# A two-layer recurrent block on eight cores: compact 64- and 32-wide blocks, convolution taps read from PSUM, a new order of layer 0, and expert products moved to the last head

## The chip, the cores and the metric

One Trainium2 chip, eight cores. Each core runs the same program on one of the eight sequences of the batch (1024 tokens, 128 channels); the cores exchange nothing. The metric is the device time in microseconds of the slowest core for one launch.

## The reference

Layer 0 is a short recurrent mixer (key, value and receptance projections of token-shifted inputs, a decayed running sum, a layer norm, an output projection) gated by a feed-forward block with 4-bit block quantisation. Layer 1, where most of the time goes, is a gated delta rule over 8 heads of 128 channels, gated by a choice of one of four experts:

```python
q = short_conv(x @ Wq.T, wq_conv); k = short_conv(x @ Wk.T, wk_conv); v = short_conv(x @ Wv.T, wv_conv)  # 4 taps, silu
q = scale ** 2 * _rmsn(q, EPS_QK); k = scale * _rmsn(k, EPS_QK)
g = -jnp.exp(A_log)[None, None, :, None] * jax.nn.softplus(a_logits + dt_bias)
beta = jax.nn.sigmoid(x @ Wb.T)
def step(S, inputs):                       # over the 1024 tokens
    q_t, k_t, v_t, g_t, b_t = inputs
    S = S * jnp.exp(g_t)[..., None]
    kv = jnp.einsum('bhd,bhdv->bhv', k_t, S)
    delta = b_t[..., None] * (v_t - kv)
    S = S + k_t[..., None] * delta[:, :, None, :]
    return (S, jnp.einsum('bhd,bhdv->bhv', q_t, S))
out = _rmsn(out, EPS_NORM) * o_norm_w * jax.nn.sigmoid(gate)
# experts: gelu(x @ W1[e] + b1[e]) @ W2[e] + b2[e], the one of the largest gate logit
x = x + attention * silu(experts)
```

All arithmetic is float32.

## The kernel before

`layer0` (line 1040 on) runs first, in two halves of 512 tokens; every engine has its own list of steps at the end of its block. On VectorE `round_hidden(g)` is the quantisation of the hidden values, `norm1`, `residual` and `norm2` the later stages; on TensorE `gate_up`, `turn_hidden`, `project_down`, `project_out`, `center1`, `center2`.

`l1_attention` treats each head's 1024 tokens as 8 chunks (`CH`) of 128. Within a chunk the delta rule is solved in blocks: `L` steps compute products of keys with keys and of keys with queries for blocks whose size doubles with the level (0 to 6), with the decays multiplied into `kq` and `ks` in place by GpSimd between two levels (lines 972 and 975; line 980 combines decays). Masked copies on VectorE (`level_copy`, line 735) put them into `akk` and `aqk`. `X` and `G` steps build the inverse level by level in `gm` (product with `akk`, mask into `xb`, product with the transposed inverse `gmt`, subtraction), `Y` steps transpose `gm` into `gmt` (line 871; Y5 on TensorE). `C` steps carry the state over the chunks: for chunk c `r` (key by state), `d` (inverse by the remainder), `s` (new state), each a round trip TensorE to VectorE (`rt`, `st`) or ScalarE (`dl`). `O`, `N`, `R`, `W` form, normalise, gate and project the output. `P` steps are the projections of the next head (`a` decay, `k`, `q`, `v`, `g` gate), `T` steps the taps of the short convolution on VectorE (line 788) from `raw`, which ScalarE copies from PSUM (line 629). `M` steps sum squares over channels. `E`, `D` and `Sq` are elementwise passes over 1024 columns; GpSimd has four of them (lines 933, 936, 942, 946). `I` and `J` set up diagonals and masks. `V` and `K` transpose values and keys.

The order is written out by hand. Each engine has a list `TURN` for the turn of one head, with steps of the head before it (C, O, N, R, W), its own, and of the head behind it (P, T, M, D, E, L0); `FILL` precedes the first turn and holds the experts' products of the first 512 tokens and half of those of the second (24 units `u`, `d`, in pairs with ScalarE's `v`), and `DRAIN` follows the last turn and holds the other 8 units. Every engine executes its list strictly in order; semaphores connect them. The expert units are one 512-column matmul each for `u` and `d`. In the trace one float32 matmul is two MATMUL instructions.

PSUM has eight banks: `b_x` (0, 1: projections, X products and, in half of bank 1, the sums), `b_l` (2, 3: L products), `b_g` (4, 5: G products), `b_o` (6, 7: outputs, state chain in 6, transposes).

```python
def halves(level):
    h = 1 << level
    return h, T // (2 * h)
EARLY_EXPERTS = GROUPS * E1 - 2          # 6 of 8 expert products in FILL
b_x = bank[0:2]; b_l = bank[2:4]; b_g = bank[4:6]; b_c, b_m = b_o = bank[6:8]
```

Of the kernel before, what the change touches and what calls it, by code (L numbers as in the profile page):

```python
# [4 lines left out]
F32 = mybir.dt.float32  # L5
U32 = mybir.dt.uint32
# [12 lines left out]
ITEMS = H1  # L19

# [28 lines left out]

def each(ap, n):  # L50

    return ap.unsqueeze(2).to_broadcast([P, ap.shape[1], n])
# [5 lines left out]
AHEAD_STEPS = ("L0a", "L0b")  # L58
# [3 lines left out]
EARLY_EXPERTS = GROUPS * E1 - 2  # L62
EARLY_UNITS = EARLY_EXPERTS * F1

# [7 lines left out]
class Counters:  # L72
# [18 lines left out]
    def start(self, eng):  # L91
# [23 lines left out]

TURN = {
    "pe": """C0d C0s C1r Pa C1d L1a C1s L1b C2r X1a C2d C2s X1b C3r G1a G1b C3d Pk C3s L2a C4r L2b C4d
        X2a C4s X2b C5r G2a G2b C5d Pq C5s L3a C6r L3b C6d X3a X3b C6s Va G3a L4a C7r G3b C7d Vb Pv L4b
        X4a Pg X4b Oa Ob G4a Na L5a G4b L5b X5a X5b Nb G5a M0 G5b L6a L6b M1 Y5a M2 L0a M3 X6a X6b Y5b
        Wa G6a M4 Wb Ka G6b Kb L0b""".split(),  # L120
    "act": """C0d e3 H C1d Ba C2d Ue Ul C3d Pk C4d F Sv C5d Pq C6d Va C7d Vb Pv Sk Pg Oa Ob e1 Na Z e2
        Sq Nb Q Y5a Y5b I Ka Kb""".split(),
    "dve": """X0a C0s X0b C1r G0a G0b Y0a L1a C1s C2r L1b Y0b X1a C2s X1b C3r G1a E G1b C3s C4r L2a Y1a
        L2b Y1b C4s X2a X2b C5r G2a Y2a G2b T01 C5s Y2b C6r L3a L3b T02 X3a X3b C6s T03 G3a C7r L4a Y3a
        T11 G3b L4b Y3b T12 X4a X4b T13 L5a G4a G4b Y4a L5b Y4b X5a X5b D Ra G5a G5b T21 L6a L6b T22 Rb
        L0a M3 X6a X6b Wa T23 M4 Wb G6a G6b L0b""".split(),
    "pool": """L1a L1b E L2a L2b L3a L3b L4a L4b Oa Ob L5a L5b Sq D L6a L6b L0a J L0b""".split(),
}
FILL = {
    "pe": """Pa u0 u1 u2 b Pk l0 d0 u3 u4 d1 d2 d3 d4 u5 u6 u7 Pq u8 l1 Pv d5 d6 u9 d7 d8 u10 u11 u12 d9  # L130
        u13 u14 u15 d10 d11 l2 M0 M1 u16 u17 u18 l3 d12 d13 d14 d15 d16 u19 d17 d18 d19 M2 M3 u20 u21 M4
        u22 d20 u23 d21 d22 d23 x L0a L0b""".split(),
    "act": """Ba Ue Ul b v0 v1 Pk v2 v3 v4 F v5 v6 v7 m0 Pq v8 m1 Pv w0 w1 v9 v10 v11 v12 Sk Sq Z v13 Q
        v14 v15 m2 m3 w2 w3 v16 v17 v18 v19 v20 v21 v22 v23 w4 w5 I x""".split(),
    "dve": """E b T01 T02 T03 T11 T12 T13 s0 M3 T21 T22 T23 M4 D x L0a L0b""".split(),
    "pool": """E Sq D J x L0a L0b""".split(),
}

DRAIN = {
    "pe": """z l4 C0d u24 C0s u25 C1r u26 u27 C1d C1s d24 C2r d25 C2d C2s l5 C3r u28 C3d C3s u29 C4r d26  # L140
        d27 C4d u30 C4s d28 C5r l6 C5d u31 C5s d29 C6r d30 C6d l7 C6s d31 C7r C7d Oa Ob Na Nb Wa Wb""".split(),
    "act": """z y0 C0d v24 C1d v25 m4 v26 C2d v27 m5 C3d v28 C4d v29 C5d m6 v30 v31 C6d w6 w7 m7 C7d Oa
        Ob y1 e1 Na Nb""".split(),
    "dve": """z C0s C1r C1s C2r C2s C3r C3s C4r C4s C5r C5s C6r C6s C7r s1 y0 y1 Ra Rb Wa Wb""".split(),
    "pool": """Oa Ob""".split(),
}

def l1_attention(nc, xn, s_acc, y_out, beta, square, masks_a, masks_x, packs, e, x1, out):
# [9 lines left out]
    ones_mean, ident, next_row = square[:, 0:P], square[:, P:2 * P], square[:, P - 1:2 * P - 1]  # L158

    with ExitStack() as ctx:  # L160
# [3 lines left out]
        raw = sb("raw", [2, 3 + T])  # L164
# [10 lines left out]
        mg = sb("mg", [T // 2])  # L175
# [43 lines left out]
        down_late, l_late = (b_g[1], b_x[0]), b_x[1]  # L219
# [12 lines left out]
        evac = sem("evac", 8)  # L232
        gproj = sem("gproj", 2)
        gact = sem("gact", 2)
        absz = sem("absz", 2)
# [7 lines left out]
        tap0 = sem("tap0", 6)  # L243
# [5 lines left out]
        sums = sem("sums", 1)  # L249
        stat = sem("stat", 5)  # L250
# [4 lines left out]
        ginit = sem("ginit", CH)  # L255
# [5 lines left out]
        kcopy = sem("kcopy", 2 * LEVELS)  # L261
        qcopy = sem("qcopy", 2 * LEVELS)
# [3 lines left out]
        xprod = sem("xprod", 2 * LEVELS - 2)  # L266
        xcopy = sem("xcopy", 2 * LEVELS)
        gprod = sem("gprod", 2 * LEVELS - 2)
        gsub = sem("gsub", 2 * LEVELS - 2)
        bturn = sem("bturn", 2 * BLOCK_LEVELS)  # L270
        gturn = sem("gturn", 2)
        tcopy = sem("tcopy", 2)
        tlast = sem("tlast", 2)
# [25 lines left out]
        def turns(engine, step):  # L299

            def steps(i, p, before=True, behind=True, own=True):
                for s in TURN[engine]:
                    if s[0] in "CONRW":
                        if before:
                            step(s, i - 1, 1 - p)
                    elif s in ("Pg", "Sv") or s[0] in "LXGYKVHe" and s not in AHEAD_STEPS:
                        if own:
                            step(s, i, p)
                    elif behind:
                        step(s, i + 1, 1 - p)  # L310
# [6 lines left out]
            steps(ITEMS - 1, 1, behind=False)  # L317
            for s in DRAIN[engine]:
                step(s, ITEMS - 1, 1)

# [14 lines left out]
        def _(sp):  # L335
            counters.start(sp)
            sp.wait_ge(oprod, upto(oprod, ITEMS - 2))
            sp.wait_ge(oq2, upto(oq2, ITEMS - 2))
            first_late = EARLY_EXPERTS % E1
            sp.dma_start(w1_late.rearrange("p (e k) -> p e k", k=F1 * P),  # L340
                         e["w1_in"][:, first_late:]).then_inc(late_in, 16)
            sp.dma_start(w2_late.rearrange("p (e f k) -> p e f k", f=F1, k=P),
                         e["w2_in"][:, first_late:]).then_inc(late_in, 16)
# [16 lines left out]
        def _(pe):  # L360
            def mm(out, lhsT, rhs, start=True, stop=True):
                return nc.tensor.matmul(out, lhsT, rhs, start=start, stop=stop)  # L362
# [7 lines left out]
            def experts(s, n):  # L370
# [5 lines left out]
                if s == "d":  # L376
                    pe.wait_ge(e_gelu, n + 1)
                    if f == 0:
                        after(pe, e_out, n // F1 - 1)
# [1264 lines left out]
```

## Time and profile before

| | us |
|---|---|
| time, median of 2 runs (771.55 to 778.41) | 774.98 |
| the profiled execution | 746.77 |
| its span, slowest core (all: 742.5 to 745.0) | 745.0 |
| TensorE busy in the span | 633.1 |
| VectorE busy | 519.5 |
| ScalarE busy | 414.9 |
| GpSimd busy | 401.5 |
| granted clock of TensorE, mean | 0.93 |

The profile is one execution on the slowest core. The two timed runs are 3.3 and 4.2% above it; stages are read from it, and their shares carry over, while the level of the timed runs is higher. Busy times of TensorE contain pipelined ends. Idle time of an engine that is not the bottleneck costs nothing.

### The profile page before, as it was taken

How to read it: one execution, taken by the hardware profiler on the slowest of the kernel's cores; microseconds unless marked ns; L12 is line 12 of the kernel's file. 1: busy time of each engine (PE TensorE's matmuls, PEld its weight loads, DVE VectorE, ACT ScalarE, POOL GpSimd, SP SyncE). 2: the span in 40 equal slices, each digit the busy share in tenths (PEclk: the TensorE clock that was granted, in tenths of full speed). 3: DMA queues.
4: the chain of work that ended last, by engine and by line, in shares of the span. 5: the costliest groups of instructions: out<-in, count | busy, mean ns of one | idle time of the engine just before them, and what ended most of it. 6: DMA issues, size and time to landing. Idle time of an engine off the chain costs nothing.

```text
span 745.0 us, 13888 instructions; the slowest of 8 cores (742.5 to 745.0 us)
## 1 busy us (share of the span) xinstructions
PE 633.1 (85%) x5299; PEld 464.6 (62%) x5299; DVE 519.5 (70%) x972; ACT 414.9 (56%) x705; POOL 401.5 (54%) x353
## 2 busy tenths in 40 slices
PE   1766649997898998899889989988998899799994
PEld 0323314444677778677767777786777677687652
DVE  6873613247895869786788778697867887775527
ACT  2253449946653755658456737556584567325444
POOL 0000013117985868685777677686858776655201
PEclk9997769999996998999899989989998999799997
DMA  8500000000000000000000000000000000001000
GB/s 244 198 0 1 0 0 1 0 0 2 2 1 1 1 2 2 1 2 1 2 1 2 2 0 2 2 1 1 3 1 1 1 2 2 0 2 41 32 1 29
DMA packets 5058, 10.95 MB, mean 15 GB/s; under 512 B 448, under 2 KB 2432, under 8 KB 4608
## 3 DMA queue, kind: packets, MB, share of 16 engines
q1 hardware_dynamic: 4992, 10.06, 4.2%
q8 instruction: 43, 0.70, 0.4%
q14 instruction: 23, 0.19, 0.1%
HBM read 9.53 MB, written 0.52 MB: 13 GB/s over the span
## 4 chain that ended last, share of the span: by engine, by line
PE 48%; POOL 10%; issue 10%; DVE 9%; ACT 8%; DVEq 0%; POOLq 0%; SPq 0%; ACTq 0%
PE bank L362 45%; POOL kq L942 3%; POOL al L936 2%; POOL ar L946 2%; POOL al L933 2%; ACT L600 2%; DVE aqk L735 2%; PE bank L367 2%; DVE ks L788 2%; DVE aw L776 1%; PE bank L514 1%; DVE xb L838 1%; DVE xb L845 1%; ACT at L655 1%; ACT aw L663 1%
## 5 line engine op out<-in xcount | busy, mean ns | idle before, releaser
L972 POOL TENSOR_TENSOR kq<-kq,dec 128x512 f32<-128x512 f32 x96 | 128.6, 1339 | 63.0 <-PE bank L362 62.4
L362 PE MATMUL bank<-kq,ks 128*128 128x128 f32 x896 | 122.9, 283 | 14.6 <-POOL kq L942 11.0
L362 PEld LDWEIGHTS bank<-kq,ks 128*128 128x128 f32 x896 | 112.2, 195 | 25.9 <-issue 21.9
L735 DVE COPY_PREDICATED akk<-masks,bank 128x256 f32<-128x256 uint32 x112 | 57.7, 517 | 60.3 <-PE bank L362 60.1
L362 PE MATMUL bank<-xn,packs 128*128 128x512 f32 x160 | 80.9, 627 | 7.0 <-SPq L95 4.5
L362 PE MATMUL bank<-gm,akk 64*64 64x64 f32 (+1 forms) x1408 | 81.8, 240 | 2.4 <-issue 1.4
L362 PEld LDWEIGHTS bank<-gm,akk 64*64 64x64 f32 (+1 forms) x1408 | 70.4, 150 | 17.1 <-issue 9.6
L975 POOL TENSOR_TENSOR ks<-ks,dec 128x256 f32<-128x256 f32 x96 | 79.9, 832 | 0.0
L693 ACT ACTIVATE dl<-bank 128x128 f32<-128x128 f32 x64 | 17.6, 276 | 86.0 <-PE bank L362 86.0
L735 DVE COPY_PREDICATED aqk<-masks,bank 128x256 f32<-128x256 uint32 x112 | 57.2, 511 | 0.0
L871 DVE STREAM_TRANSPOSE gmt<-gm 128x512 f32<-128x512 f32 x80 | 56.2, 703 | 0.3
L362 PE MATMUL bank<-xb,gmt 64*64 64x64 f32 x1280 | 51.3, 223 | 1.4 <-DVE xb L845 0.7
L960 POOL TENSOR_TENSOR o<-o,q 128x512 f32<-128x512 f32 x16 | 21.1, 1318 | 55.6 <-ACT o L698 55.6
L362 PEld LDWEIGHTS bank<-xb,gmt 64*64 64x64 f32 x1280 | 42.4, 134 | 13.8 <-DVE xb L845 9.1
L362 PEld LDWEIGHTS bank<-xn,packs 128*128 128x128 f32 x160 | 27.6, 195 | 32.1 <-issue 16.9
L920 POOL MEMSET akk<- 128x2048 f32 x1 | 1.8, 1805 | 84.9 <-POOLq L1042 84.9
L845 DVE TENSOR_TENSOR xb<-bank,masks 128x256 f32<-128x256 f32 x96 | 39.4, 411 | 11.7 <-issue 5.9
L788 DVE SCALAR_TENSOR_TENSOR cv<-raw,packs,cv 128x1024 f32<-128x1024 f32 x24 | 46.1, 1920 | 0.1
L704 ACT ACTIVATE gmt<-bank 128x256 f32<-128x256 f32 x16 | 6.0, 377 | 65.8 <-PE bank L514 65.8
L946 POOL TENSOR_TENSOR ar<-cq,ks 128x1024 f32<-128x1024 f32 x8 | 22.1, 2763 | 37.0 <-ACT cq L676 37.0
L788 DVE SCALAR_TENSOR_TENSOR ks<-raw,packs,ks 128x1024 f32<-128x1024 f32 x24 | 34.8, 1448 | 3.8 <-ACT raw L629 3.8
L362 PE MATMUL bank<-st,kq 128*128 128x128 f32 x112 | 24.2, 298 | 13.0 <-DVE st L881 12.2
(251 smaller groups left out, 1467.4 us busy)
## 6 DMA issues: line engine op xcount, KB each, us to landing
packs<-in_packs SPq DMA_DIRECT2D x1, 2104.0 KB, 17.2
z_wab<-in_wab SPq DMA_DIRECT2D x1, 1152.0 KB, 10.3
kst<-in_w SPq DMA_DIRECT2D x1, 1024.0 KB, 15.0
vs<-in_w SPq DMA_DIRECT2D x1, 1024.0 KB, 16.2
kq<-in_w SPq DMA_DIRECT2D x2, 512.0 KB, 5.7
z_x_tok<-in_x SPq DMA_DIRECT2D x2, 256.0 KB, 5.5
z_x_chan<-in_x_t SPq DMA_DIRECT2D x1, 512.0 KB, 8.4
q<-in_wg SPq DMA_DIRECT2D x2, 256.0 KB, 10.8
```

The costliest lines, as they stand in the source:

```text
L362: return nc.tensor.matmul(out, lhsT, rhs, start=start, stop=stop)
L367: last = nc.tensor.transpose(chunk(out, g), chunk(src, 4 * half + g), ident)
L693: A(dl[:, c, :], b_c[:, 0:P], ACT.Copy).then_inc(dcopy, 1)
L735: return V.copy_predicated(dst, mask.bitcast(U32), src)
L788: V.scalar_tensor_tensor(dst, src, w, dst, ALU.mult, ALU.add).then_inc(conv, 1)
L845: V.tensor_tensor(first(x, l), b_x[half][:, 0:256].rearrange("p (n t) -> p n t", t=h), mask, ALU.mult).then_inc(xcopy, 1)
L871: V.transpose(gmt[:, p, cols(half)], gm[:, cols(half)]).then_inc(bturn, 1)
L942: G.tensor_tensor(kq[:, p, 1, :], cq[:], al[:], ALU.mult).then_inc(qqd, 1)
L946: G.tensor_tensor(ar[:], cq[:], ks[:, p, :], ALU.mult).then_inc(qk, 1)
L960: G.tensor_tensor(o2[:, cols(half)], o2[:, cols(half)], q2[:, p, cols(half)], ALU.add).then_inc(oq2, 1)
L972: G.tensor_tensor(x, x, ahead[:, part].unsqueeze(1).unsqueeze(3).to_broadcast([P, 2, n // 2, h]), ALU.mult).then_inc(lup, 1)
L975: G.tensor_tensor(x, x, each(behind[:, part], h), ALU.mult).then_inc(lup, 1)
```

## The change

- **Compact blocks.** `akk`, `gm`, and new `gmc` and `aqc` hold only the two 64x64 diagonal blocks of each chunk, side by side in 64 columns; full 128-wide `gmt` and `aqk` are filled once per head (steps `Eg`, `Eq`, on VectorE). X, G and Y steps handle all 8 chunks at once, no longer in halves. `X` uses bank 4, `G` bank 5. Copies of key products and of X products out of PSUM are plain copies on ScalarE with no mask; VectorE's masked copies set the G result. Level 6 is one 64x64 block.
- **Tiles.** For levels 0 to 4 each L product of a 128-chunk is split into four products of 32 keys with 32 tokens (128 rows, 32 columns of the array, placed by `tile_position`), and each X and G product into four on the diagonal 32x32 tiles. Level 5 uses 64-wide tiles, and its G step adds a transposed product which replaces the transposes of Y5 on TensorE.
- **Sums** (`M0`, `M2`): four matmuls each of 256 columns in column strips of 32, then a VectorE transpose.
- **Taps from PSUM.** Banks 0 and 1 are one tensor `wide` of 1024 columns. ScalarE copies once with the last tap's weight; `raw` and its copies are gone; VectorE's taps read `wide`, shifted, and the next projection waits for the third tap.
- **GpSimd to VectorE.** The passes of `E` (two), `Dq` and `Sq` go to VectorE; the diagonal of `gm` goes from ScalarE (`I`) to GpSimd's `J`.
- **Tables.** Loads of ScalarE's function tables are written into its lists (`e`, `h`).
- **Order.** New lists; the last turn and the drain are one list `LAST`. `EARLY_EXPERTS` is 4: 16 of the 32 units are in `LAST`, with weights loaded again by five DMAs.
- **Layer 0.** All `gate_up` and `multiply` steps of the second half come ahead of `round_hidden` of the first; ScalarE's table switches follow.

```diff
-EARLY_EXPERTS = GROUPS * E1 - 2
+EARLY_EXPERTS = E1
+NARROW_UNITS = EARLY_UNITS + 2 * F1
-    "pe": """C0d C0s C1r Pa C1d L1a C1s L1b C2r X1a C2d C2s X1b C3r G1a G1b C3d Pk C3s L2a C4r L2b C4d
-        X2a C4s X2b C5r G2a G2b C5d Pq C5s L3a C6r L3b C6d X3a X3b C6s Va G3a L4a C7r G3b C7d Vb Pv L4b
-        X4a Pg X4b Oa Ob G4a Na L5a G4b L5b X5a X5b Nb G5a M0 G5b L6a L6b M1 Y5a M2 L0a M3 X6a X6b Y5b
-        Wa G6a M4 Wb Ka G6b Kb L0b""".split(),
+    "pe": """L1a -C0d -C0s L1b -C1r +Pa -C1d Va -C1s -C2r X1 -C2d L2a -C2s -C3r +Pk G1 -C3d L2b L3a -C3s -C4r
+        -C4d -C4s L3b -C5r X2 -C5d Vb -C5s +Pq -C6r L4a -C6d G2 -C6s L4b -C7r L5a -C7d X3 Pg -Oa -Ob
+        G3 +Pv L5b X4 L6a G4 L6b -Na X5 -Nb G5 +M0 +L0a +M2 +L0b -Wa -Wb X6 Ka Kb G6 +M4""".split(),
...
+    "dve": """-C0s -C1r G0 Y0 L0 -C1s -C2r L1 -C2s -C3r +E -C3s G1 -C4r +T01 -C4s +T02 -C5r +T03 L2 Y1 -C5s -C6r
+        L3 -C6s G2 -C7r +T11 Y2 +T12 +T13 L4 +D G3 +Sq Y3 +T21 L5 +T22 G4 +T23 Y4 L6a L6b +Dq -Ra
+        -Rb G5 -Wa Y5 -Wb +M3 Eg +M4 Eq""".split(),
+    "pool": """L1a L1b L2a L2b L3a L3b L4a L4b L5a -Oa -Ob L5b L6a L6b +L0a +L0b +J""".split(),
...
# L on TensorE
+                        if l < SMALL_LEVELS:
+                            for n, q in enumerate(EIGHTHS):
+                                v = c * 32 + n % 2 * 16
+                                out = b_l[l % 2][q, :].rearrange("p (two v) -> p two v", two=2)[:, :, v:v + 16]
+                                rhs = kq[:, p, :, c * P + q.start:c * P + q.stop].rearrange(
+                                    "p two (n t) -> p two n t", t=2 * h)[:, :, :, h:2 * h]
+                                last = mm(out, ks[:, p, c * P + q.start:c * P + q.stop], rhs,
+                                          tile_position=(0, q.start))
# X on TensorE
+                        if l < SMALL_LEVELS:
+                            for n, q in enumerate(EIGHTHS):
+                                v, w = c * 32 + n % 2 * 16, c * 64 + n % 2 * 32
+                                last = mm(b_inv[q, v:v + 16], akk[q, l % 2, w:w + 32], first(gm[q, w:w + 32], l),
+                                          tile_position=(q.start, q.start))
# sums
+                    for j in range(4):
+                        last = mm(b_x[1][32 * j:32 * j + 32, k * P:(k + 2) * P], ones_mean[:, 0:32], src[:, :, j, :],
+                                  tile_position=(0, 32 * j))
# ScalarE
-                        A(dst[:, cols(half)], b_x[half][:], ACT.Copy, scale=w).then_inc(tap0, 1)
-                        A(raw[:, t % 2, 3 + half * HALF:3 + (half + 1) * HALF], b_x[half][:],
-                          ACT.Copy).then_inc(evac, 1)
+                    A(dst, wide[:], ACT.Copy, scale=w).then_inc(tap0, 1)
+                        A(second(akk[:, l % 2, :], l), packed(b_l[l % 2][:, 0:256], l), ACT.Copy,
+                          scale=-1.0).then_inc(kcopy, 1)
+                        A(xb[:, 0:256], b_inv[:, 0:256], ACT.Copy).then_inc(xcopy, 1)
# VectorE
-                    src, dst = raw[:, t % 2, tap:tap + T], (ks[:, p, :], cq[:], cv[:])[t]
+                    src, dst = wide[:, 0:T - n], (ks[:, p, n:], cq[:, n:], cv[:, n:])[t]
+                    V.copy_predicated(in_chunks(first(gm[:], l), l), mask(by_row, l),
+                                      in_chunks(packed(b_back[:, 0:256], l), l)).then_inc(gset, 1)
# layer 0, VectorE
             multiply(0, 3)
+            multiply(1, 0)
+            multiply(1, 1)
+            multiply(1, 2)
+            multiply(1, 3)
             round_hidden(0, n=4)
             norm1(0)
-            multiply(1, 0)
-            multiply(1, 1)
+            round_hidden(1, n=5)
+            norm1(1)
             residual(0)
...
```

## Rows read from the trace of the kernel before

**Rows 1.** Head of the page.
```profile
span 745.0 us, 13888 instructions; the slowest of 8 cores (742.5 to 745.0 us)
```

**Rows 2.** Busy time by stretch: length, then each engine's busy us (instructions), TensorE's clock, DMA.
```profile
37.00:110.27 73.27, 42.60 (x101) 19.20 (x99) 35.23 (x44) 32.38 (x47) 2.16 (x2) 0.78 0.00 0
110.27:171.85 61.58, 60.22 (x170) 29.03 (x170) 20.81 (x26) 44.18 (x63) 15.06 (x8) 0.96 0.00 1
171.85:235.42 63.57, 55.20 (x561) 46.24 (x560) 48.55 (x86) 36.25 (x65) 52.42 (x45) 0.89 0.01 2
...
381.71:449.81 68.10, 62.84 (x626) 50.61 (x625) 54.93 (x106) 41.96 (x72) 49.57 (x44) 0.95 0.01 2
...
646.26:699.00 52.74, 48.03 (x556) 40.40 (x556) 37.17 (x87) 18.44 (x37) 29.15 (x35) 0.97 0.08 27
699.00:745.00 46.00, 33.29 (x122) 17.89 (x122) 19.78 (x34) 22.09 (x37) 3.33 (x2) 0.91 0.03 12
```

**Rows 3.** Order of time on VectorE in layer 0, with the idle time before.
```profile
72.31 0.69 DVE L1514 TENSOR_TENSOR z_sg<-z_s,z_g 128x512 f32<-128x512 f32 x1 [11.98 <-ACT z_g L1343]
```

**Rows 4.** Waits of TensorE in one turn: us, times, longest.
```profile
PE bank L362 <- POOL kq L942: 1.8, 1, 1.8
PE bank L362 <- DVE st L881: 1.7, 1, 1.7
```

**Rows 5.** Busy time by stretch around a fall of the clock.
```profile
426.00:428.00 2.00, 0.18 (x2) 0.12 (x3) 2.00 (x4) 0.76 (x2) 2.00 (x2) 1.00 0.00 0
...
430.00:432.00 2.00, 2.00 (x10) 1.93 (x10) 1.97 (x5) 0.00 (x0) 2.00 (x2) 0.50 0.00 0
```

**Rows 6.** Order of time on TensorE: start, length, operation, tile, count.
```profile
385.32 1.88 PE L362 MATMUL bank<-xn,packs 128*128 128x512 f32 x4
387.04 0.38 PE L362 MATMUL bank<-dl,kst 128*128 128x128 f32 x2
387.26 1.06 PE L362 MATMUL bank<-kq,ks 128*128 128x128 f32 x8
388.15 0.39 PE L362 MATMUL bank<-st,kq 128*128 128x128 f32 x2
...
389.59 0.68 PE L362 MATMUL bank<-gm,akk 64*64 64x64 f32 x16
390.20 0.49 PE L362 MATMUL bank<-dl,kst 128*128 128x128 f32 x2
...
397.85 1.15 PE L362 MATMUL bank<-gm,akk 64*64 64x64 f32 x32
398.93 0.49 PE L362 MATMUL bank<-dl,kst 128*128 128x128 f32 x2
...
423.87 0.95 PE L362 MATMUL bank<-square,at 128*128 128x1 f32 x8
424.68 0.63 PE L514 MATMUL bank<-square,gm 128*128 128x128 f32 x4
```

**Rows 7.** Matmuls in flight (x) in stretches of 20 ns inside an X step.
```profile
380.91:380.93 0.02, 0.02 (x4) 1.00 0.00 0
...
380.97:380.99 0.02, 0.02 (x6) 1.00 0.00 0
```

**Rows 8.** Groups of one turn by line and form: busy us, mean ns.
```profile
L942 POOL TENSOR_TENSOR kq<-cq,al 128x1024 f32<-128x1024 f32 x1 | 3.3, 3338 | 0.0
...
L933 POOL TENSOR_TENSOR al<-al,aw 128x1024 f32<-128x1024 f32 x1 | 2.4, 2357 | 2.5 <-DVE aw L776 2.5
...
L735 DVE COPY_PREDICATED akk<-masks,bank 128x256 f32<-128x256 uint32 x15 | 8.0, 532 | 6.8 <-PE bank L362 6.8
...
L788 DVE SCALAR_TENSOR_TENSOR cq<-raw,packs,cq 128x1024 f32<-128x1024 f32 x3 | 3.8, 1251 | 0.0
...
L704 ACT ACTIVATE gmt<-bank 128x256 f32<-128x256 f32 x2 | 0.7, 374 | 8.2 <-PE bank L514 8.2
```

**Rows 9.** DMA issues of the page: tile, count, size, us to landing.
```profile
kq<-in_w SPq DMA_DIRECT2D x2, 512.0 KB, 5.7
```

More of the change, by code:

```diff
@@ L299, in turns, with steps @@
         def turns(engine, step):
-            def steps(i, p, before=True, behind=True, own=True):
+            def steps(i, p, before=True, behind=True):
                 for s in TURN[engine]:
-                    if s[0] in "CONRW":
+                    if s[0] == "-":
                         if before:
[L305 to L310, printed above, removed]
+                            step(s[1:], i - 1, 1 - p)
+                    elif s[0] == "+":
+                        if behind:
+                            step(s[1:], i + 1, 1 - p)
+                    else:
+                        step(s, i, p)
             for s in FILL[engine]:
@@ L316, in turns @@
                 steps(2 * j + 2, 0)
-            steps(ITEMS - 1, 1, behind=False)
-            for s in DRAIN[engine]:
-                step(s, ITEMS - 1, 1)
+            for s in LAST[engine]:
+                if s[0] == "-":
+                    step(s[1:], ITEMS - 2, 0)
+                else:
+                    step(s, ITEMS - 1, 1)
         def is_last(i, n=1):
@@ L474, in step @@
                 if s[0] == "X":
-                    l, half = level(s)
-                    pe.wait_ge(gsub, upto(gsub, i, 2 * l - 1 + half))
-                    if l in (1, 2, 3, 4) and not is_last(i):
-                        pe.wait_ge(evac, upto(evac, i + 1, 2 * l - 1 + half))
-                    if l == 6 and half and not is_last(i):
-                        pe.wait_ge(stat, upto(stat, i + 1, 2))
-                    pe.wait_ge(kcopy, upto(kcopy, i, 2 * l + half + 1))
-                    for g in range(4):
-                        c = 4 * half + g
-                        for q in ((slice(0, 64), slice(64, P)) if l < LEVELS - 1 else (slice(0, P),)):
-                            last = mm(b_x[half][q, g * 64:(g + 1) * 64], chunk(akk[q, p, :], c)[:, q],
-                                      first(chunk(gm[q], c), l))
@@ L499, in step @@
-                    for g in range(4):
-                        c = 4 * half + g
-                        if l < LEVELS - 1:
-                            for q in (slice(0, 64), slice(64, P)):
-                                last = mm(b_g[half][q, g * 64:(g + 1) * 64], chunk(gmt[q, p, :], c)[:, q],
-                                          first(chunk(xb[q, l % 2, :], c), l))
-                        else:
-                            last = mm(b_g[half][:, g * 64:(g + 1) * 64], chunk(xb[:, 2, :], c),
-                                      second(chunk(gmt[:, p, :], c), l))
@@ L625, in step @@
                         act.wait_ge(vtr, upto(vtr, i - 1))
[L626 to L637 removed]
+                    act.wait_ge(proj, upto(proj, i, 2 * t + 4))
```

567 lines of the change are left out of this document (327 added, 240 removed).

## Prediction

> **What bounds the kernel now.** I read the page's head first (a span of 745.0 us [rows 1]), then a table of stretches, then the waits of TensorE, then its order of time in one turn. A mean over stages proves little, so the stretches are what to look at [rows 2]: layer 0 from 37 to 110.27 us, the fill (experts of the first half and the preparation of head 0) to 171.85, the first turn to 235.42, six turns of one head each, the last turn from 646.26 to 699, and the drain. A steady turn lasts 68.1 us, and TensorE is busy 62.8 of them against 54.9 for VectorE, 49.6 for GpSimd and 42.0 for ScalarE. In the fill TensorE is busy 60.2 of 61.6 us. So both stages are TensorE's. Layer 0 is not: TensorE works 42.6 of 73.3 us there and VectorE 35.2, so it is a chain of waits; VectorE stood 12 us ahead of its first residual [rows 3].
>
> What is not work in a turn? TensorE waits 1.8 us for GpSimd's last key/query product and 1.7 us for the first state copy of a head [rows 4]. Its granted clock is full for most of the turn, but just after the first of these gaps (0.18 us busy in 2 us) it is at the lower level, 1.2 instead of 2.4 GHz [rows 5]. The turn's mean of 0.95 [rows 2] means a tenth of the turn at the lower level, 6.8 us, which costs 3.4 us.
>
> **What one instruction of TensorE costs.** The trace has two instructions for one float32 matmul. From start to start in the order of time [rows 6]: four of 512 columns take 1.72 us, 0.43 each; eight of 128 columns on 128-wide weights 0.89 us, 0.111 each; eight of one single column on 128-wide weights 0.81 us, 0.101 each, so that is the price of loading 128 columns of weights. The 64x64 steps take 0.61 us for 16 and 1.08 us for 32: 0.029 us for each more, and 0.14 us that is paid once. A load of 64 columns should cost half of 0.101, 0.05 us; they come at 0.029 each, so two go on at the same time. Narrow stretches show it: the matmuls in flight go from four to six within 60 ns, and not one by one [rows 7]. So the two quadrants of a chunk run side by side, and a pair costs about 0.059 us, its load plus 8 ns.
>
> **TensorE's work in a turn, before.** Key/query products (L): 112 x 0.111 = 12.4 us. Inverse products (X and G), levels 1 to 5: 320 x 0.029 = 9.3. Level 6: 32 on 128-wide weights, 0.101 each, 3.2. The transposes of Y5: 8 x 0.11 = 0.9. The sums M: 32 x 0.101 = 3.2. A trip from 128-wide to 64-wide tiles and back costs the 0.14 us that a step pays once, and I estimate about as much for the step behind it, 0.3 in all; there are some 17 such trips in the list, 5.1. Together 34.1 of the 62.8 us. The rest (projections, state chain, outputs, the clock) is left as it is.
>
> **After.** L, levels 0 to 4: 64 instructions a level in place of 16, each with 32 columns of weights (0.101/4 = 0.025, with some overhead 0.027) and 32 moving columns. They use all 128 rows and differ only in the column strip. The trace has no such case: bounds are one after another, 320 x 0.027 = 8.6 us, and four at a time, 2.2. I take the upper one, as in the 64x64 pairs both the rows and the columns differ. Level 5, 32 with 64-wide weights, 1.9; level 6, 16 x 0.111 = 1.8. L: 12.3 (5 at best). X and G, levels 1 to 4: eight steps of 64 instructions on the diagonal 32x32 tiles. Here rows and columns differ as in the pairs, so four should go at a time: 16 groups x (0.025 + 0.008) = 0.53 us a step, 4.2 in all; one at a time at 0.029 it would be 14.8. Level 5: 64 x 0.029 = 1.9, the added transposed product (which replaces a VectorE transpose) 0.7, level 6 on 64-wide weights 32 x 0.059 = 1.9. X and G: 8.7. M: 16 instructions of 256 columns, 3.4 one after another, 0.9 four at a time, I take 1.3. Trips between tile shapes: L now makes them too, about 22 x 0.3 = 6.6. Together 28.9: 5.2 us less than before, and with the wide bounds between 13 less and 6 more.
>
> By the Trainium skill, "TensorE: Matmul & The Clock Gate", Part 3, a weight load overlaps matmuls in flight only when their row groups differ. By it L would stay at 12.3 us and X and G fall to 8.7, which is the sum above; no row here shows the L case.
>
> **The other engines.** GpSimd hands its four passes over 1024 columns (2.4 to 3.3 us each, 10.9 in all) to VectorE, where such a pass costs 1.25 us, as its taps for the queries do [rows 8]: 49.6 becomes about 38 us. VectorE gives up 29 masked copies of 256 columns (0.53 each, 15.2) and some 37 passes and transposes of 256 or 512 columns in the X, G and Y steps (0.4 to 0.7 each, 20.8), and gets 6 masked copies, 2 small ones, the G steps, 5 transposes and four copies back into full blocks (about 13.3), the four passes (5.0) and one transpose for the sums (0.7). Taps read from PSUM cost what the uncontended ones cost, 1.25 us [rows 8], 2.8 less; below, 1.1 us, one column a cycle at the rate of the masked copies, would save 1.4 more; above, two of the masked copies' slowed rate, 2.1 us for 1024 columns, would cost 7 more. 54.9 becomes 37, at most 45. ScalarE loses six raw copies, eight diagonal copies, three table loads of seven and the cost of split passes (about 11.5), and gets 15 copies at 0.37 [rows 8], 5.6: 42 becomes 36. None of the three reaches 60 us, so these moves cost nothing as long as the turn stays TensorE's. What the taps do cost is a place in the queue: banks 0 and 1 now hold a projection until its third tap, so the next projection waits for them. Projection, copy and three taps take 1.8 + 1.2 + 3.8 us, three times 20 us in a turn of 60, and the list puts 15 us between two of them, so this is covered; state steps that come behind a tap on VectorE may wait up to 1.2 us each.
>
> A turn: 68.1 - 5.2 (work) - 1.8 (GpSimd no longer stands between the queries and level 6) - 2.5 (most of the clock's loss goes with that gap) + 1.5 (the state chain, eight steps of three round trips, now has less work in between to hide it) = 60 us. Six turns: -48.
>
> First turn: 63.6 us with GpSimd busy 52.4 and a clock of 0.89 [rows 2], 7 us lost to the clock. GpSimd drops by 11, TensorE by 5: -14.
>
> Fill: eight units (two matmuls of 512 columns) leave it, 32 x 0.43 = 13.8 us of the engine that sets it. Behind them stands the choice of the experts, which earlier had other units beside it, 2 us: -12.
>
> Last turn and drain, 98.7 us: the eight units come here. In them TensorE is idle 4.7 + 12.7 us, most of it in the tail, which stays. +13.8, of which some 3 go into gaps, and -5.2 for the tiles: +5. Their five DMAs, three before, are issued behind the last squares and statistics of head 7, with nothing else in SyncE's queue; a load of 512 KB lands in 5.7 us [rows 9], and the first late unit stands at least 20 us behind, so they are covered. Without that cover they would cost 6 us.
>
> Layer 0: all products of the second half come ahead of the rounding of the first, so VectorE does not stand at the residual, and ScalarE keeps one table. The idle stretch of 12 us is what can be won, twice at most, nothing at least. I take 9: -9.
>
> Sum: 745 - 48 - 14 - 12 + 5 - 9 = 667 us of span. The profiled execution took 746.8 us, 1.8 more than its span: 669, a factor of 0.896. The two timed runs lie at 771.6 and 778.4, 3.3 to 4.2% above the profiled execution. On their footing the factor gives 694. I can't tell on which the new kernel will be measured, and put 682 between.
>
> **Rivals.** (a) *The small tiles go one at a time.* X and G then take 14.8 in place of 4.2 us: +10.6 a turn, over 7.5 turns +79, 748 us, no change. The pairs speak against it [rows 7]. The Trainium skill, "TensorE: Matmul & The Clock Gate", Part 1, has a floor of about 25 ns from start to start however few columns; by it a step takes 1.6 us, +8.6 a turn, 733 us. In rows 7 two matmuls start within one 20 ns stretch, which speaks against a floor across tiles. Chance 8%. (b) *Column strips overlap too.* L falls to 5 us and M to 0.9: -7.7 on TensorE, but then the state chain (24 round trips of 0.95 us) and the level chain set the turn, and about 4 are left: -30, 639 us. Nothing in the trace speaks against it. 15%. (c) *Latency sets the turn.* VectorE's long taps and passes stand ahead of state steps, and each of eight waits half a pass: +4 a turn, 697 us. For it: VectorE's queue is as strict as before and gets four more long passes. 12%. (d) *The clock.* With 32-wide tiles most of the array is empty at a time, and with shorter work the gaps grow. Where the clock is at its lower level, work takes twice the time [rows 5]. If half of TensorE's 55 us in each turn ran at it, a turn would cost 24 more, 7.5 turns 180, less what is hidden behind chains: about 820, slower. It decides from 10 us a turn at the lower level beyond today's 6.8 on (then 745). Against it: with 320 instructions on 64x64 tiles, half the array each, the mean of a turn is 0.95 today [rows 2]. 7%. (e) The forecast, 58%.
>
> **How the numbers follow.** (e), (b) and (c) make 85% and reach from 639 on the profile's footing to 697 x 1.038 = 724 on the other; the range 640 to 728 takes them with the bounds of the taps. About 2% either way is what a measurement of this kernel can tell. All three are faster; (a) is the same, with a part of the clock case; (d) is slower: 0.85, 0.08, 0.07.
>
> **What would show it.** A turn near 60 us; an X or G step of levels 1 to 4 near 0.5 us; an L level near 1.7 (or 0.5, rival b); VectorE near 40 us a turn; no wait of TensorE for a GpSimd product of queries; a granted clock of 0.95 or more in a turn; layer 0 ending near 101 and the first turn starting near 150. I am wrong if X or G takes over 1.2 us a step, if the clock of a turn falls below 0.85, or if TensorE's waits in a turn go over 10 us.

## The result and the profile after

Timed beside the kernel before, the changed kernel takes 625.8 us (median of 12 runs, 614 to 636) against 764.5 (10 runs). The ratio is 0.825, with a 95% interval of 0.821 to 0.828. Both medians mix executions in which every core keeps its clock (about 617 and 748 us) with longer ones in which some cores run part of the way at a lower clock, and the ratio is taken from the former. The forecast was 682 with a range from 640 to 728: the sign was right, the size was not, and the time lies below the range. The profiled execution took 617.7 us, with a span of 616.0 against 745.0 [rows 1] and 667 forecast.

Head and busy time of the page:

```profile
span 616.0 us, 21735 instructions; the slowest of 8 cores (607.5 to 616.0 us)
PE 520.6 (85%) x9459; PEld 340.3 (55%) x9459; DVE 408.3 (66%) x667; ACT 369.8 (60%) x630; POOL 300.5 (49%) x333
```

Busy time by stretch, with the columns of [rows 2] and its stages in the same order: layer 0, fill, first turn, one steady turn, last turn, drain.

```profile
37.00:97.78 60.78, 39.23 (x101) 17.82 (x99) 36.02 (x43) 29.25 (x45) 1.23 (x2) 0.87 0.00 0
97.78:147.79 50.01, 44.72 (x187) 20.98 (x187) 28.09 (x30) 38.27 (x47) 8.95 (x9) 0.94 0.00 0
147.79:194.51 46.72, 36.62 (x1099) 25.42 (x1098) 35.39 (x47) 27.70 (x46) 36.59 (x43) 0.86 0.02 4
...
302.00:353.27 51.27, 47.78 (x1147) 34.19 (x1144) 40.09 (x67) 35.32 (x64) 37.51 (x41) 0.97 0.01 3
...
509.91:571.37 61.46, 56.43 (x1047) 40.30 (x1046) 20.86 (x45) 31.50 (x58) 25.94 (x33) 0.70 0.13 41
571.37:616.00 44.63, 37.15 (x150) 20.04 (x148) 18.10 (x33) 22.12 (x39) 2.53 (x2) 0.95 0.03 12
```

Against [rows 2], with the forecast in brackets: layer 0 ends 12.5 us earlier (9), the fill is 11.6 us shorter (12), the first turn 16.9 (14). The six steady turns, from 194.51 to 509.91, take 315.4 us where they took 410.8: 95.4 less, where I had put 48. Last turn and drain are 7.4 us longer (5). Of the 51 us between the forecast span of 667 and the measured 616, 47 lie in one term, the steady turn: 52.6 us on average and 51.3 in the turn shown, not 60.

What TensorE still waits for in such a turn, against [rows 4] (us, times, longest). GpSimd's 1.8 us is gone, as forecast; 3.0 of the 3.5 us that are left wait for copies of the state chain.

```profile
PE bank L395 <- DVE st L998: 1.6, 3, 0.7
PE bank L395 <- ACT dl L796: 1.0, 3, 0.4
PE bank L395 <- issue: 0.4, 1, 0.4
PE bank L395 <- DVE rt L991: 0.4, 1, 0.4
```

TensorE's order of time in the same turn, against [rows 6]; the cost of a step is the distance to the next start.

```profile
309.43 0.76 PE L395 MATMUL bank<-kq,ks 128*32 128x32 f32 x64
310.12 0.49 PE L395 MATMUL bank<-dl,kst 128*128 128x128 f32 x2
...
319.57 0.46 PE L395 MATMUL bank<-kq,ks 128*32 128x32 f32 x32
320.02 0.49 PE L395 MATMUL bank<-rt,gmt 128*128 128x128 f32 x2
...
322.44 0.69 PE L395 MATMUL bank<-kq,ks 128*64 128x64 f32 x16
323.06 0.49 PE L395 MATMUL bank<-rt,gmt 128*128 128x128 f32 x2
323.48 0.73 PE L395 MATMUL bank<-gm,akk 32*32 32x16 f32 x64
324.13 1.13 PE L395 MATMUL bank<-xn,packs 128*128 128x512 f32 x2
```

Half an L level (32 instructions on 128*32 tiles) takes 0.45 us, where eight on 128*128 took 0.89 [rows 6]. An X step on the diagonal 32*32 tiles takes 0.65 us for 64 instructions: 16 groups of four at 32 ns, and 0.14 once. That is the forecast step (0.53, and the trip). An L step is built in the same way: two halves that follow each other (64 instructions) take 0.69 us, so the second 32 cost 0.24, which is eight groups of four strips at 30 ns, and 0.21 is paid once.

The idle stretch of VectorE ahead of the residual in layer 0, 11.98 us in [rows 3], is now 6.0, which is 6 of the 12.5 us; over the whole stage VectorE's idle time falls from 38.0 [rows 2] to 24.8 us.

```profile
DVE z_sg L1618 <- ACT z_g L1447: 6.0, 1, 6.0
```

### The profile page after: what moved, and what is told of

It is laid out like the page before. It is cut to its first block, busy times and chain, and to the rows that moved or that the text cites. A ratio compares the mean times of both kernels' runs of the same rounds, so it can differ in the third digit from the quotient of the medians.

```text
span 616.0 us, 21735 instructions; the slowest of 8 cores (607.5 to 616.0 us)
## 1 busy us (share of the span) xinstructions
PE 520.6 (85%) x9459; PEld 340.3 (55%) x9459; DVE 408.3 (66%) x667; ACT 369.8 (60%) x630; POOL 300.5 (49%) x333
## 4 chain that ended last, share of the span: by engine, by line
PE 54%; ACT 10%; issue 8%; DVE 8%; POOL 3%; DVEq 0%; SPq 0%; ACTq 0%; POOLq 0%
PE bank L395 40%; PE wide L395 12%; PE bank L400 2%; ACT L683 1%; POOL kq L1075 1%; DVE st L998 1%; ACT at L690 1%; DVE al L874 1%; DVE aw L871 1%; ACT aw L766 1%; ACT dl L796 1%; POOL ks L1078 1%; ACT cq L779 1%; ACT osb L803 1%; ACT at L758 1%
## 5 line engine op out<-in xcount | busy, mean ns | idle before, releaser
L1075 POOL TENSOR_TENSOR kq<-kq,dec 128x512 f32<-128x512 f32 x96 | 115.0, 1198 | 70.6 <-PE bank L395 68.1
L395 PE MATMUL bank<-kq,ks 128*32 128x32 f32 (+2 forms) x2944 | 67.2, 212 | 9.5 <-POOL ks L1078 7.2
L395 PE MATMUL wide<-xn,packs 128*128 128x512 f32 x128 | 70.7, 679 | 3.6 <-SPq L109 3.6
L395 PEld LDWEIGHTS bank<-kq,ks 128*32 128x32 f32 (+1 forms) x2944 | 55.3, 122 | 27.2 <-issue 10.8
L395 PEld LDWEIGHTS bank<-gm,akk 32*32 32x32 f32 (+1 forms) x2432 | 39.1, 119 | 16.9 <-issue 9.5
L395 PE MATMUL bank<-gm,akk 32*32 32x16 f32 (+2 forms) x2432 | 44.5, 193 | 2.0 <-issue 1.5
L395 PEld LDWEIGHTS bank<-xb,gmc 32*32 32x32 f32 (+1 forms) x2304 | 29.5, 113 | 18.6 <-issue 10.4
L395 PE MATMUL bank<-xb,gmc 32*32 32x16 f32 (+1 forms) x2304 | 33.8, 188 | 3.0 <-issue 2.1
L888 DVE SCALAR_TENSOR_TENSOR cq<-wide,packs,cq 128x1023 f32<-128x1023 f32 (+2 forms) x24 | 30.4, 1268 | 6.9 <-ACT cq L710 6.6
L888 DVE SCALAR_TENSOR_TENSOR cv<-wide,packs,cv 128x1023 f32<-128x1023 f32 (+2 forms) x24 | 30.7, 1278 | 3.8 <-ACT cv L710 3.7
L395 PE MATMUL bank<-rt,gmt 128*128 128x128 f32 x112 | 29.8, 353 | 3.4 <-DVE rt L991 3.3
```

The lines of the kernel that those rows point to most:

```text
L888: V.scalar_tensor_tensor(dst, src, w, dst, ALU.mult, ALU.add).then_inc(conv, 1)
L1075: G.tensor_tensor(x, x, ahead[:, part].unsqueeze(1).unsqueeze(3).to_broadcast([P, 2, n // 2, h]), ALU.mult).then_inc(lup, 1)
```

## The experiments

Theory T: the turn fell because TensorE's small products got cheap, column strips included, and the other engines were out of the way. Rivals: the strips don't overlap and the gain is elsewhere; the clock decides; a chain of other engines sets the turn. A turn is measured below from one first softplus copy (`at` from `wide`, ScalarE) to the next. The comparisons are of single turns, at equal clock where there are some; where all edited kernels are set against "the changed kernel", its turn at full clock is the one shown at the end of this section (51.2 us, TensorE busy 46.8).

**serial_l: the four strips in a row.** The same instructions, but all chunks of one column strip before the next strip.

```diff
-for g in range(4):
-    for n, q in enumerate(EIGHTHS):
+for n, q in enumerate(EIGHTHS):
+    for g in range(4):
```

> The changed kernel with the same L matmuls of levels 0 to 4 in another order: all of one column strip in a row instead of the four strips in turn. Theory (strips of columns load and run side by side, which the forecast took for one after another): a half step of 32 instructions, 0.45 us in the changed kernel, goes to 1.0 to 1.2 us, ten half steps make +6 us a turn, 7.5 turns +45: about 660 us. Rival (narrow instructions are simply cheap, in whatever order): no change, 617 us.

Order of time on TensorE (core 0), and the stretch of a turn:

```profile
253.90 0.90 PE L395 MATMUL bank<-kq,ks 128*32 128x32 f32 x32
254.73 0.49 PE L395 MATMUL bank<-dl,kst 128*128 128x128 f32 x2
...
258.87 1.51 PE L395 MATMUL bank<-kq,ks 128*32 128x32 f32 x64
260.31 0.49 PE L395 MATMUL bank<-dl,kst 128*128 128x128 f32 x2
```

```profile
251.31:306.89 55.58, 53.06 (x1147) 39.10 (x1144) 40.20 (x67) 35.24 (x64) 36.61 (x42) 0.94 0.01 3
306.89:359.87 52.98, 50.35 (x1147) 37.10 (x1144) 40.29 (x67) 35.44 (x63) 36.34 (x41) 1.00 0.01 3
```

0.83 us for the half level against 0.45, with nothing changed but the order: neighbours in the list that use different column strips do overlap. The parts of a step tell more than its mean. Of 64 in a row the second 32 cost 0.61 us here and 0.24 in the changed kernel. Instruction by instruction the trace has starts 32 ns apart within one strip, and only at the change of the strip do two strips run together; in the changed kernel four start within 20 ns, one a strip, and the next four 32 ns after them. So strips overlap four at a time, and the assumption "one after another" was wrong; the price of one, forecast as 27 ns, is 32. The size expected for the whole (660) was not met: the runs took 626.6 and 633.6 us, 9 to 16 more than the changed kernel's profiled 617.7. The step itself went to 0.83 and not to 1.0 to 1.2, and a turn grew by only 1.8 us at full clock, with TensorE busy 3.5 us longer.

**l_64, xg_64, all_64: tiles of 64.** In the changed kernel L of levels 0 to 4 (l_64), X and G of levels 1 to 4 (xg_64), or both (all_64) go on 64-wide tiles.

```diff
-if l < SMALL_LEVELS:
+if l < 0:
```

> The changed kernel with the L products of levels 0 to 4 in 64-wide tiles (two per chunk) instead of 32-wide. A half step becomes like that of level 5, 0.62 us against 0.45: +1.7 us a turn, 7.5 turns +13: about 630 us. Rival (wide tiles do not overlap, price of the kernel before, 0.89 us a half step): +4.4 us a turn, about 650 us.

> The changed kernel with its inverse products of levels 1 to 4 as 16 products on 64x64 tiles in place of 64 on the diagonal 32x32 tiles; same sums. A step of these levels cost 0.65 us on 32x32 tiles and 1.05 on 64x64 ones of the same kernel (level 5): 8 x 0.4 = 3.2 us of TensorE a turn more. Theory (a turn is TensorE's time, at the clock granted): a turn from 51.3 to 54.5, the whole 20 to 27 us slower (about 640 to 645). Rival (the turn now hangs on the chain of levels and states): less than 1 us a turn, under 8 in all.

> The changed kernel with both the key/query products and the inverse products on tiles 64 wide in place of 32: 1.7 + 3.2 = 4.9 us of TensorE work a turn more than the changed kernel, whose TensorE waits 3.5 us of a turn. Alone, at the full clock, the first made the turn 0.6 us longer and the second 1.1. Theory (waits absorb part of the work, then TensorE sets the turn): together 2.5 to 4 us a turn at full clock, 54 to 55 us, with each 6% of lower clock adding 3; the whole 20 to 35 us slower. Rival (additive): 1.7 us a turn, 53, under 16 in all.

One turn at full clock each; l_64, xg_64 (core 3), all_64 (core 0):

```profile
320.64:372.48 51.84, 48.80 (x987) 34.73 (x984) 40.31 (x67) 35.54 (x63) 36.85 (x41) 1.00 0.01 3
```

```profile
251.68:303.94 52.26, 49.61 (x891) 36.01 (x888) 39.94 (x67) 35.58 (x63) 36.30 (x41) 1.00 0.01 2
```

```profile
250.99:305.53 54.54, 51.73 (x731) 37.72 (x728) 40.54 (x67) 35.46 (x63) 36.11 (x41) 1.00 0.01 2
```

Runs: l_64 626.6 and 639.4 us, xg_64 640.7 and 643.4 (a third at 703), all_64 642.6 to 659.3, a ratio of 0.863 (0.857 to 0.869). The expected lengths of a turn were missed for the first two: at full clock TensorE is busy 2.0 and 2.8 us longer, but the turn grew by 0.6 and 1.1 only, where 1.7 and 3.2 were expected. That xg_64 as a whole came out at the expected 640 to 645 is luck: most of its turns ran at a mean clock of 0.91 to 0.94 and took 55 to 57 us. For all_64, forecast when these two were known, the turn of 54.5 us lies where waits that absorb the first part put it (54 to 55), not at the additive 53.

**serial_xg: the diagonal tiles in a row.** As serial_l, for X and G of levels 1 to 4.

> The changed kernel with the X and G matmuls of levels 1 to 4 ordered tile by tile, all eight chunks on one 32x32 tile before the next. Theory (the four diagonal tiles overlap): a step of 64 instructions goes from 0.65 us to 1.7 to 2.0 us, eight steps +10 us a turn, 7.5 turns +70: about 690 us. Rival (cheap in any order): 617 us.

Order of time (core 2) and two turns (core 1):

```profile
311.89 1.89 PE L395 MATMUL bank<-gm,akk 32*32 32x16 f32 x64
313.72 1.09 PE L395 MATMUL bank<-kq,ks 128*64 128x128 f32 x8
```

```profile
339.36:399.24 59.88, 57.24 (x1147) 43.34 (x1144) 39.88 (x67) 35.69 (x64) 34.75 (x39) 0.97 0.01 3
399.24:470.82 71.58, 69.04 (x1147) 51.56 (x1144) 40.19 (x67) 35.68 (x63) 36.35 (x41) 0.76 0.01 2
```

1.83 us a step against 0.65: four diagonal tiles go side by side when they are neighbours in the list (32 ns for four); in a row on one tile their starts are 32 ns apart, 28 on the mean of the step, as two tiles run together at each change of the tile. The whole went further up than the expected 690, to 731.8, 753.3 and 814.8 us, as the clock fell with it: the same turn costs 60 us at a mean clock of 0.97 and 71.6 at 0.76. So at the price of rival (a) the kernel would indeed have won little.

**before_l_strips: the strips alone, in the kernel before.** Levels 0 to 4 of L on 128*32 tiles, everything else as before.

```diff
+if l < 5:
+    for n in range(4):
+        ... mm(out, ks[:, p, strip n], rhs, tile_position=(0, 32 * n))
+    continue
```

> The kernel before with one part alone: L products of levels 0 to 4 in four column strips of 32, all else as before. Theory (TensorE sets the turn and the strips overlap): a half step goes from 0.89 to 0.45 us, -4.4 us a turn, 7.5 turns -33: about 714 us on the footing of 747. Rival (another engine or the queues hold the turn): less than 2 us a turn, 732 to 747 us.

A turn and one half level (core 0):

```profile
379.33:448.47 69.14, 62.49 (x889) 47.48 (x875) 55.46 (x105) 41.85 (x73) 49.97 (x43) 0.90 0.01 2
```

```profile
336.11 0.46 PE L362 MATMUL bank<-kq,ks 128*32 128x32 f32 x32
```

This expectation failed. The half level is as cheap as it should be, but the kernel took 768.3 and 776.7 us, more than the expected 714 and more than the rival's 732 to 747. Its cores 0 to 3 have spans of 753.0 to 755.4 us at a mean clock of 0.88, where the fastest cores of the kernel before, timed beside it, have 743.0 to 744.9 at 0.93: the part alone made the kernel some 10 us slower. The turn did not fall at all: 69.1 us for 68.1. Its mean clock went from 0.95 to 0.90, which is 13.8 us at the lower level for 6.8, and by the mean clock costs 3.5 us more; at full clock its work would be 62.5 - 6.9 = 55.6 us, for 62.8 - 3.4 = 59.4 before, 3.8 less. The clock took back 3.5 and waits grew from 5.3 to 6.7 us, 1 us more than was saved. From the last mark to the end it is 168 to 170 us for 162, at a mean clock of 0.85 for 0.94. GpSimd's key/query product still cost TensorE its 1.8 us there. One part alone is worth less than nothing; the rival "the clock decides" is right for this kernel. Why the clock fell is not shown: the small tiles and the longer waits came together.

**pool_passes: the four passes back on GpSimd.** The changed kernel, but softplus sum, query-key product and scaled queries go to GpSimd.

```diff
-"dve": ... -C2s -C3r +E ... +D G3 +Sq Y3 ... L6b +Dq -Ra
+"pool": L1a L1b L2a L2b +E ... L5b +Sq +Dq L6a
```

> The changed kernel with the four passes over 1024 columns (two of the softplus sum, the key-query product, the scaled queries) back on GpSimd, which is then busy some 37.5 + 10.9 - = 48 us of a turn of 51.3, with VectorE at 35. Theory (the turn could only fall below the 60 us that was forecast because GpSimd was relieved too): the turn grows by 3 to 8 us, the whole by 20 to 60. Rival (TensorE's work alone brought the turn down, GpSimd's load is covered): under 1 us a turn, under 8 in all.

A turn, what TensorE and ScalarE wait for in it, and GpSimd's pass (core 4):

```profile
318.78:377.96 59.18, 51.56 (x1147) 35.59 (x1144) 39.55 (x61) 35.44 (x63) 44.27 (x44) 0.88 0.01 3
```

```profile
PE bank L395 <- ACT dl L796: 4.2, 4, 3.2
...
ACT al L769 <- POOL al L1035: 4.1, 1, 4.1
```

```profile
L1032 POOL TENSOR_TENSOR al<-al,aw 128x1024 f32<-128x1024 f32 x1 | 2.4, 2359 | 0.1
```

A turn of 58 to 61 us where the same TensorE instructions take 51.2; the ratio is 0.895 (0.886 to 0.905), and the profiled execution took 662.5 us against 617.8 of after_again beside it, 45 more. GpSimd is busy 44 of 59 us, so it isn't full. It is late: ScalarE waits 4.1 us for a sum that two passes of 2.4 us make behind queued products, the state copies `dl` queue behind that wait, and TensorE stands up to 3.2 us for one of them. Of the 8.0 us in the turn shown, 3.2 are waits of TensorE (7.6 for 4.4), and 4.8 are the lower clock, at which the same work takes 51.6 us and not 46.8. So without the move the cheap tiles leave a turn at 58 to 61 us. That this is near the forecast 60 is chance: the forecast had the passes on VectorE. (Where the passes stand in GpSimd's list was a choice; another place might cost less.)

**layer0_old: layer 0 in the old order.** The three engines' lists of layer 0 as before.

> The changed kernel with the three engines' lists of layer 0 in the order of the kernel before. Layer 0 ended at 97.8 us with the new order and 110.3 before. Theory (the order alone made it): layer 0 ends near 110 and the kernel is 10 to 14 us slower. Rival (the shorter layer 0 comes from elsewhere, or the fill absorbs it): under 4 us.

The first turn-marking copy comes at 112.4 to 115.2 us on the eight cores, where it comes at 98.7 to 101.7 in the changed kernel; most steady turns stay at 51.2 to 51.8. The two runs took 629.9 and 646.8 us, the first 12.1 above the changed kernel's profiled 617.7. So the order alone made the 12.5 us, and nothing behind absorbs it.

**last_fill, both_fill, thin_fill: does the lower clock of the last turn cost time?** Stretches of the changed kernel in its last turn:

```profile
526.00:529.00 3.00, 3.00 (x92) 2.57 (x85) 0.77 (x2) 0.88 (x4) 2.54 (x5) 0.50 0.00 0
...
541.00:544.00 3.00, 3.00 (x70) 2.21 (x69) 1.43 (x3) 0.28 (x1) 2.23 (x4) 0.50 0.00 0
544.00:547.00 3.00, 3.00 (x5) 1.01 (x3) 0.00 (x0) 0.53 (x1) 0.00 (x0) 0.57 0.00 0
547.00:550.00 3.00, 3.00 (x82) 2.66 (x82) 0.00 (x0) 1.62 (x4) 0.22 (x1) 1.00 0.02 5
```

The clock stays at its lower level for 18 us although TensorE is busy throughout, mostly on narrow tiles, and is full again after a run of instructions of 512 columns. So unused wide matmuls, into a bank that is free, were put where the steady turn has its projections.

```diff
+if s[0] == "f":
+    pe.wait_ge(stat, upto(stat, ITEMS - 1))
+    for n in range(2):
+        mm(b_x[1][:], packs[:, i, W_A:W_A + P], xn[:, cols(n)])
```

> The changed kernel with three pairs of unused 512-column matmuls (into a bank that the last turn does not use; their result is thrown away) put into TensorE's list of the last turn, at the places where the steady turn has its projections. In the changed kernel 37.5 us of the last turn ran at the lower clock, although TensorE was fully busy from 526 to 545 with narrow tiles, and the clock rose where matmuls of 512 columns came. Theory (narrow tiles keep the clock low, wide ones raise it): the stretch at the lower clock shrinks to 10 us or less and the span falls by 8 to 14 us for 2.6 us of added work. Rival 1 (the clock follows the waits, the filler only adds work): the stretch stays, the span grows by 2 to 5 us. Rival 2 (state chain sets the last turn, not TensorE's rate): the stretch shrinks but the span changes by less than 3 us.

> The run before plus five unused 512-column matmuls in the first turn, at the places where the steady turn has the state chain of the head before. There the changed kernel has 10 us at the lower clock and TensorE waits 10 of 46 us for the level chain of VectorE and GpSimd. Theory: the clock stays up; since the other engines set the first turn, at most 3 to 5 us are won there. Rival (the first turn hangs on the chain alone): 0 to 2 us longer than the run before.

> The changed kernel with six unused matmuls of 256 columns (0.43 us at full clock, about one wait of the state chain) in the last turn, where TensorE waits for the state chain, before the clock falls, and five of 512 columns in the first turn. The three pairs of 512 columns in the run before them shortened the lower clock of the last turn from about 30 to 10 us on every core, but its length stayed at 152 us: each pair took 1.7 to 3.5 us out of the chain. Theory (the same clock at a quarter of the price): the last turn and drain fall from 152 to 146 to 149 us, the first turn from 46 to 44, the whole is 4 to 8 us faster than the changed kernel beside it. Rival (the state chain, not the rate of TensorE, sets the last turn): within 3 us of it.

> The changed kernel itself, unaltered, as the footing on this chip for the three beside it. Theory and rival alike: a ratio to the kernel before between 0.81 and 0.84.

Same place in last_fill (core 7):

```profile
515.00:520.00 5.00, 4.18 (x74) 2.27 (x74) 1.85 (x4) 0.31 (x2) 3.26 (x5) 0.81 1.00 374
...
530.00:535.00 5.00, 5.00 (x103) 2.89 (x102) 1.92 (x5) 1.33 (x4) 1.87 (x3) 0.60 0.02 5
535.00:540.00 5.00, 4.95 (x202) 4.01 (x190) 1.92 (x5) 1.85 (x8) 3.53 (x5) 1.00 0.01 3
```

The longest stretch at the lower level falls from 27 to 38 us on the eight cores to 3 to 10, but from the last mark to the end the cores take 149.4 to 153.3 us in last_fill, 151.1 to 157.1 in the changed kernel: the expected 8 to 14 us were not won. The three pairs were not free, as each took 1.7 to 3.5 us of TensorE's time, so the gain of the clock and the price of the filler may have cancelled. thin_fill has six of 256 columns there, and the five of both_fill in the first turn: its stretch is 17 to 24 us, the end takes 149.0 to 154.0. Its ratio is 0.828 (0.824 to 0.831), that of the changed kernel again on the same chip 0.826 (0.823 to 0.829): no difference. last_fill gave 0.802 (0.797 to 0.806) against its own runs of before, but all of those took 766 us or more, and its own two fastest (615.3, 615.7) are those of the changed kernel (614.3 to 617.7); there is no gain in it.

So no filler paid. That the lower clock costs nothing does not follow, and the unedited kernel speaks against it. Its cores differ in the length of the low stretch; from the last mark to the end, core 0 (37.5 us low) and core 4 (27.3 us):

```profile
458.93:616.00 157.07, 139.01 (x2266) 92.74 (x2264) 77.25 (x140) 85.96 (x155) 63.06 (x74) 0.86 0.07 20
```

```profile
457.80:609.50 151.70, 134.40 (x2267) 89.88 (x2264) 77.31 (x140) 86.09 (x155) 63.10 (x74) 0.88 0.07 21
```

10.2 us more at the lower level go with 5.4 us more in length, and the two cores with 34.1 us lie between (154.8 and 155.2). Below 27 us the time stays: after_again has cores with 20.4 and 23.9 us at 151.3 and 151.0. So the rival holds for the first 27 us, where the state chain has the time, and not for what lies above.

both_fill took 622.2 to 631.2 us, no better either. Its first turn is 43.4 and 43.8 us on two cores and 44.5 to 47.2 on the others, against 45.3 to 46.2 in last_fill; 3 to 5 us less were hoped for. It gave the row that was still missing, an unedited turn at full clock:

```profile
198.82:250.03 51.21, 46.82 (x1147) 33.10 (x1144) 39.84 (x66) 35.31 (x63) 35.74 (x39) 1.00 0.01 3
```

## What sets the turn now

The turns shown from the experiments lie near one line. TensorE busy plus 2.7 us gives l_64 51.5 (51.8 measured), xg_64 52.3 (52.3), serial_l 53.1 (53.0) and 55.8 (55.6), all_64 54.4 (54.5), serial_xg 59.9 (59.9) and 71.7 (71.6). Only the changed kernel lies above it: 46.8 + 2.7 = 49.5 and 47.8 + 2.7 = 50.5, but 51.2 both times. So a turn of the edited kernels takes TensorE's work plus some 2.7 us of waits, and no profiled steady turn of any kernel takes less than 51.2, whatever the clock between 0.97 and 1.00. That floor isn't TensorE's rate; the waits left in the turn are on state copies, so I take it for the state chain, but no run shortened that chain, and this stays open. A floor alone isn't enough either: where the lower clock stretches the changed kernel's work to 50.9 us (thin_fill), the turn is 54.4, with 3.5 us of waits and not 2.7. With the floor it can be said why undoing a part cost less than its work: the first 1.7 us disappear in it.

## Why the prediction failed

**The steady turn, the failed step.** Forecast: 68.1 - 5.2 (work) - 1.8 (GpSimd's wait) - 2.5 (clock) + 1.5 (chain) = 60. Measured: work at full clock from 59.4 to 46.8, -12.6; the clock's loss from 3.4 to 1.0 us, -2.4; waits from 5.3 to 3.5 us, -1.8. Sum 16.8, and 68.1 - 16.8 = 51.3. The two figures of the clock are not found alike: 3.4 is worked out from the mean clock, 1.0 is the difference to the turn at full clock; by the mean clock it would be 1.7, and the work 13.3 less. Clock and GpSimd's wait were near the forecast. The work was 7.4 us off, and the 1.5 us that I added for a barer chain did not come.

The work, term by term (after): L was put at 12.3 us and with some ten of the 22 trips at 15.3; it is 7.8 at most from start to start (ten half levels of 0.45, two of 0.62, two of 1.02, trips included). X and G with their trips were 12.3 and are 10.1, M was 1.3 and is 0.85. So 18.7 us, and not 28.9: 10.2 less. On the side of before I had credited 34.1 us, but 18.7 + 12.6 makes it 31.3, 2.8 less: there too the trips, at 0.3 us each, were put too dear. The net is the 7.4. The term that carries it is the strips of L, where I had two bounds, 8.6 us one after another and 2.2 four at a time for levels 0 to 4, and took the upper one. Ten half levels of 0.45 are 4.5, of which 2.1 are what a step pays once, its trip. So the strips took 2.4 us, near the lower bound, for a forecast of 8.6: that is 6 of the 7.4.

By the Trainium skill, "TensorE: Matmul & The Clock Gate", Part 3, weight loads overlap only across row groups; that was the bound I took. The trace disagrees: the weight loads of four strips that share all rows start within 20 ns, and 0.45 against 0.83 us for the same 32 instructions shows what that gives. The Trainium skill, "TensorEngine Tiling (Array Packing)", Key Properties, has different tiles load and multiply in parallel, and with that it agrees.

**Rival (b)** named the mechanism, at 15%, but then capped it: "the level chain set the turn, and about 4 are left", a turn of 56 us. The least turn measured is 51.2. The 24 round trips of 0.95 us beside it are 23 us and cap nothing at 56. The present waits, 5.3 us in all, give a bound from the forecast's own terms: 68.1 - 5.2 - 7.7 - 2.5 = 52.7 with every wait kept. Without the cap (b) gives 669 - 58 = 611 us on the profiled footing, with it 639, where 617.7 was measured.

**The other engines.** VectorE 40.1 us a turn (forecast 37, at most 45), ScalarE 35.3 (36), GpSimd 37.5 (38). A tap from PSUM takes 1.28 us (1.25). That GpSimd's passes had to leave was priced at 1.8 us only; pool_passes shows 7 to 8 us in the changed kernel, at the place tried, since a late sum holds ScalarE, ScalarE the state copies, and those TensorE and its clock.

**The rest.** Fill -11.6 (-12), first turn -16.9 (-14), last turn and drain +7.4 (+5), layer 0 -12.5 (-9): right in sign, and at most 3.5 us off each. The last turn's sum came out near by luck: its mean clock fell from 0.97 to 0.70, by the mean clocks up to 17 us, which no term of the forecast has, and the tiles and gaps gave back what the forecast did not count on. In layer 0 the idle stretch that was to give the 9 us gave 6. Rivals (c) and (d) did not come in the whole kernel. But (d) is real in its parts: the strips alone lose 3.5 of the 3.8 us to the clock, and serial_xg runs turns at 0.76. Three slips in the working changed no chance: (d) would not decide from 10 us more at the lower level, which by its own rule cost 5 and not 10; the wide bound above is 7.5 more, not 6; and (c) is 699 on the profiled footing, not 697.

The footing added its part: I put 682 between the two footings, 13 us above the 669 of the profiled one. The median came out 8 us above its own profile's 617.7.

## What to carry to other kernels

Independent small products that are neighbours in TensorE's list and lie on different tiles, by columns alone or by rows and columns, run side by side; where the trace has no case, both bounds belong in the range as whole outcomes, not only in a side sentence. Bound a gain by rows: the time less the work saved, with every present wait kept, is an estimate; a feeling that "other chains will take over" is none. And judge a part within the whole: here the cheap strips alone made the kernel slower, and taking the passes' move back cost 45 us, because a late pass on one engine reaches TensorE through two queues and its clock.

## What was not expected of the hardware

Products on 128*32 tiles in one column strip start 32 ns apart, and four in four strips start within 20 ns, with the next four after 32 ns; a step pays about 0.2 us once on top (0.45 us for 32 instructions, 0.69 for 64). The clock can stay at its lower level for 18 us while TensorE is busy without a gap, mostly on narrow tiles, and it rose in a run of 512-column instructions. A kernel with less TensorE work can get a lower clock: 0.90 for 0.95 a turn in before_l_strips, with 1.4 us more waits. In the last turn an X step was held for 1.50 us with no releaser in the trace, while the weight loads moved 359 GB/s; four other cores were held at the same step, for 0.43 to 2.10 us. Whether the loads held its instructions back wasn't tried.
